# Text and image cross-attention in one kernel: TensorE's fp32 transpositions and products regrouped

### Which function is being tuned?

```python
q   = heads(x @ W_q);  k_t, v_t = heads(text @ W_k), heads(text @ W_v)
probs_t  = softmax(q @ k_t.T * 0.25)
text_out = probs_t @ v_t
k_ip, v_ip = heads(ip @ W_k_ip), heads(ip @ W_v_ip)
qsem  = l2norm(probs_t @ text)                  # per head, 512 channels
fused = q @ k_ip.T * 0.25 + 0.5 * (qsem @ l2norm(ip).T)
ip_out = (softmax(fused) * mask) @ v_ip
out = (text_out + ip_out) @ W_out + b_out + x
```

### Which lines change?

Three things change in the order of TensorE's instructions. In slots 4 and 9 the transposition of the maxima comes first in the slot, ahead of the piece. The transpositions of the head outputs come ahead of the products with the image values that are summed onto them: those of the third tile move from the piece TILE2 into the piece PIP, one slot earlier, to columns 256 to 511 of the shared bank, and those of the first two tiles to the start of TILES01. In the slots of K_TRANSPOSED and PIP the products come right behind the piece, ahead of the scores; in the slot of Q2 they come last, behind the transposed scores. ScalarE copies the turned maxima ahead of the image probabilities, and VectorE and ScalarE read the third tile from its new columns.

```diff
--- before.py
+++ after.py
@@ -57,6 +57,7 @@
 NM_AT = PARTS * QUAD
 DEPTH = PARTS * QUAD + 4
 STACK_DMAS = 2 * PARTS
+TILE2_AT = S
 
 Q01, Q2, K_ROWS, K_TRANSPOSED, VG, PIP, TILE2, TILES01, OUT0, OUT1 = range(10)
 PIECES = [(K_ROWS, 1), (K_TRANSPOSED, 1), (OUT1, -3), (Q01, 2), (PIP, -2), (TILE2, -2), (TILES01, -2),
@@ -392,6 +393,21 @@
 
                 for n, (stationary, moving) in enumerate(operands):
                     last = mm(dst, stationary, moving, start=n == 0, stop=n == len(operands) - 1)
+                return last
+
+            def head_outputs(b, m, at):
+
+                for q in range(QB):
+                    last = mm(sharedP[0:ROWS[m], at + q * P:at + (q + 1) * P],
+                              on[b % 2][:, q, m * P:m * P + ROWS[m]], ident[:], start=m != 1 and q == 0, stop=False,
+                              is_transpose=True, skip_group_check=True)
+                return last
+
+            def add_image_values(par, m, at):
+
+                for n, (half, p) in enumerate(((0, pipThi), (1, pipThi), (0, pipTlo))):
+                    last = mm(sharedP[0:ROWS[m], at:at + S], vbd[par][:, half, m * P:m * P + ROWS[m]], p[:],
+                              start=False, stop=n == 2, skip_group_check=True)
                 return last
 
             def bank_piece(piece, b):
@@ -442,24 +458,18 @@
                                   stop=k == KE - 1, skip_group_check=True)
                 elif piece == PIP:
                     pe.wait_ge(pip_done, b + 1)
+                    pe.wait_ge(on_done, b + 1)
                     for q in range(QB):
-                        last = tr(sharedP[0:H * N_IP, q * P:(q + 1) * P], pip[par][:, q, :], ident[:])
-                elif piece in (TILE2, TILES01):
-                    if piece == TILE2:
-                        pe.wait_ge(on_done, b + 1)
-                        pe.wait_ge(vbd_ready, b + 1)
-                    tiles = (0, 1) if piece == TILES01 else (2,)
-                    for m in tiles:
-                        for n, (half, p) in enumerate(((0, pipThi), (1, pipThi), (0, pipTlo))):
-                            mm(sharedP[0:ROWS[m], m % 2 * S:m % 2 * S + S],
-                               vbd[par][:, half, m * P:m * P + ROWS[m]], p[:],
-                               start=m == tiles[0] and n == 0, stop=False, skip_group_check=True)
-                    for m in tiles:
-                        for q in range(QB):
-                            at = m % 2 * S + q * P
-                            last = mm(sharedP[0:ROWS[m], at:at + P], on[par][:, q, m * P:m * P + ROWS[m]],
-                                      ident[:], start=False, stop=True, is_transpose=True,
-                                      skip_group_check=True)
+                        tr(sharedP[0:H * N_IP, q * P:(q + 1) * P], pip[par][:, q, :], ident[:])
+                    last = head_outputs(b, 2, TILE2_AT)
+                elif piece == TILE2:
+                    pe.wait_ge(vbd_ready, b + 1)
+                    last = add_image_values(par, 2, TILE2_AT)
+                elif piece == TILES01:
+                    for m in (0, 1):
+                        head_outputs(b, m, m * S)
+                    for m in (0, 1):
+                        last = add_image_values(par, m, m * S)
                 else:
                     q = piece - OUT0
                     rows = slice(q * P, (q + 1) * P)
@@ -526,9 +536,13 @@
                                   rhs[b % 2][:, PAIR_AT[u], h * ZW:h * ZW + YW], start=True, stop=True)
                 last.then_inc(y_mm, 1)
 
+            PRODUCTS_FIRST = (K_TRANSPOSED, PIP)
+
             for b in PASSES:
                 for s in range(UNITS):
                     piece, off = PIECES[s]
+                    if s % HALF == HALF - 1:
+                        max_transposes(b, s // HALF)
                     bank_piece(piece, b + off)
                     if b == -2 and s == 3:
                         ip_keys()
@@ -536,15 +550,13 @@
                         ip_values()
                     if b == -1 and s == 2:
                         ip_spread()
+                    if piece in PRODUCTS_FIRST:
+                        products(*unit(b, s - 7))
                     scores(*unit(b, s + 2))
-                    if s % HALF == HALF - 1:
-                        max_transposes(b, s // HALF)
-                        products(*unit(b, s - 7))
-                        if is_batch(b):
-                            pe.wait_ge(nmT_ready, 2 * b + s // HALF + 1)
-                        scores_transposed(*unit(b, s - 6))
-                    else:
-                        scores_transposed(*unit(b, s - 6))
+                    if s % HALF == HALF - 1 and is_batch(b):
+                        pe.wait_ge(nmT_ready, 2 * b + s // HALF + 1)
+                    scores_transposed(*unit(b, s - 6))
+                    if piece not in PRODUCTS_FIRST:
                         products(*unit(b, s - 7))
 
 
@@ -629,8 +641,8 @@
                 elif piece == PIP:
                     copy(pipThi[:], sharedP[0:H * N_IP, 0:S]).then_inc(pipT_high, 1)
                 elif piece == TILE2:
-                    copy(oThi[0:ROWS[2], 2, :], sharedP[0:ROWS[2], 0:S])
-                    copy(oTlo[0:ROWS[2], 2, :], sharedP[0:ROWS[2], 0:S]).then_inc(oT_done, 1)
+                    copy(oThi[0:ROWS[2], 2, :], sharedP[0:ROWS[2], TILE2_AT:TILE2_AT + S])
+                    copy(oTlo[0:ROWS[2], 2, :], sharedP[0:ROWS[2], TILE2_AT:TILE2_AT + S]).then_inc(oT_done, 1)
                 elif piece == TILES01:
                     copy(oThi[:, 0:2, :], sharedP[:, 0:2 * S].rearrange("p (m s) -> p m s", m=2)
                          ).then_inc(oT_done, 1)
@@ -696,10 +708,10 @@
             for b in PASSES:
                 for s in range(UNITS):
                     piece, off = PIECES[s]
+                    if s % HALF == HALF - 1:
+                        max_rows(b, s // HALF)
                     if piece in BEFORE_EXP:
                         bank_piece(piece, b + off)
-                    if s % HALF == HALF - 1:
-                        max_rows(b, s // HALF)
                     exp_unit(*unit(b, s + 1))
                     if s == 8:
                         roots(b - 1)
@@ -944,7 +956,7 @@
                                     oThi[:, 0:2, :].bitcast(f32), ALU.subtract).then_inc(bank_free, 1)
                 else:
                     dve.wait_ge(oT_done, 2 * b + 1)
-                    v.tensor_tensor(oThi[ROWS[2]:P, 2, :], sharedP[0:ROWS[2], 0:S],
+                    v.tensor_tensor(oThi[ROWS[2]:P, 2, :], sharedP[0:ROWS[2], TILE2_AT:TILE2_AT + S],
                                     oThi[0:ROWS[2], 2, :].bitcast(f32), ALU.subtract).then_inc(bank_free, 1)
 
             def output(b, q):
```

### What does the profiler show before the change?

The page is one execution under the profiler, slowest core; times in us unless marked ns, Lnnn a source line. Parts: engine busy times, 40 slices in busy tenths (PEclk is TensorE's granted clock), DMA queues, the critical chain, the costliest instruction groups (busy, mean ns, idle before and its releaser), DMA issues.

```text
span 915.8 us, 24636 instructions
## 1 busy us (share of the span) xinstructions
PE 872.9 (95%) x6698; PEld 843.0 (92%) x6698; DVE 736.6 (80%) x3880; ACT 708.5 (77%) x2637; POOL 491.5 (54%) x578
## 2 busy tenths in 40 slices
PE   4579999999999999999999999999999999999995
PEld 4468999999999999999999999999999999999984
DVE  3747888888888889888888888888888888888983
ACT  3268888888788888788888888788888788888851
POOL 1645665555566655555665555566655555664210
PEclk9879999999999999999999999999999999999996
DMA  7534544544445454445544544454455445544310
GB/s 261 145 74 118 134 136 131 144 123 123 134 130 139 129 142 131 126 120 138 135 138 135 143 120 120 125 144 134 135 139 133 125 121 136 138 108 108 92 53 29
DMA packets 71256, 116.48 MB, mean 127 GB/s; under 512 B 15360, under 2 KB 45520, under 8 KB 71120
## 3 DMA queue, kind: packets, MB, share of 16 engines
q1 hardware_dynamic: 70592, 114.75, 46.2%
q10 hardware_dynamic: 528, 0.17, 0.1%
HBM read 41.79 MB, written 10.81 MB: 57 GB/s over the span
## 4 chain that ended last, share of the span: by engine, by line
PE 91%; DVE 4%; ACT 3%; issue 1%; DMA 0%; DVEq 0%; ACTq 0%
PE yP L525 31%; PE sharedP L394 18%; PE stP L511 9%; PE scoresP L486 8%; PE sharedP L419 4%; PE sharedP L454 4%; PE sharedP L437 4%; PE sharedP L439 3%; PE sharedP L460 2%; PE sharedP L441 2%; PE sharedP L423 2%; PE stP L498 2%; ACT prob L657 1%; PE sharedP L429 1%; PE sharedP L446 1%
## 5 line engine op out<-in xcount | busy, mean ns | idle before, releaser
L525 PE MATMUL yP<-rhs,probT 116*128 116x138 f32 x2560 | 353.6, 280 | 0.0
L657 ACT ACTIVATE prob<-scoresP,nm 128x116 f32<-128x116 f32 x1280 | 351.8, 364 | 0.0
L525 PEld LDWEIGHTS yP<-rhs,probT 116*128 116x128 f32 x2560 | 323.7, 189 | 1.5
L842 DVE SCALAR_TENSOR_TENSOR yp<-yP,prob 128x116 f32<-128x116 f32 x1280 | 276.9, 271 | 13.0 <-PE yP L525 12.7
L809 DVE TENSOR_REDUCE nm<-scoresP 128x4 f32<-128x464 f32 x320 | 202.3, 633 | 57.5 <-PE scoresP L486 57.3
L673 ACT ACTIVATE probT<-stP 116x512 f32<-116x512 f32 x320 | 193.4, 604 | 15.9 <-PE stP L511 15.9
L486 PE MATMUL scoresP<-ks,qs 96*128 96x240 f32 x640 | 136.7, 295 | 10.1 <-ACT prob L657 10.1
L511 PE MATMUL stP<-qs,ks 100*116 100x256 f32 x640 | 138.6, 298 | 0.8 <-ACT probT L673 0.7
L1053 POOL TENSOR_TENSOR clo<-cT,cvhi 128x464 fp32r<-128x464 f32 x32 | 37.7, 1178 | 143.9 <-DVE fsh L908 133.1
L486 PEld LDWEIGHTS scoresP<-ks,qs 96*128 96x128 f32 x640 | 102.1, 192 | 13.0 <-ACT prob L657 9.2
L842 DVE DVE_READ_ACCUMULATOR yp<-yP,prob 128x1 f32 x1280 | 103.3, 81 | 0.0
(11 more groups left out here) (135 smaller groups left out, 1795.8 us busy)
## 6 DMA issues: line engine op xcount, KB each, us to landing
xT<-in_xt SPq DMA_DIRECT2D x32, 384.0 KB, 3.4
qs<-qhi SPq DMA_DIRECT2D x128, 96.0 KB, 2.6
ks<-kdhi SPq DMA_DIRECT2D x128, 90.0 KB, 2.1
xn_both<-in_x SPq DMA_DIRECT2D x32, 320.0 KB, 3.2
out_y<-y_both SPq DMA_DIRECT2D x32, 320.0 KB, 2.6
qs<-qhi SPq DMA_DIRECT2D x128, 64.0 KB, 2.0
cT<-in_ctxt SPq DMA_DIRECT2D x32, 240.0 KB, 3.7
ks<-kdhi SPq DMA_DIRECT2D x128, 60.0 KB, 2.0
```

The source lines that it names most:

```text
L525: last = mm(yP[u % 2][:, q, h * YW:(h + 1) * YW], probT[:, u % 2, h, q * P:(q + 1) * P], rhs[b % 2][:, PAIR_AT[u], h * ZW:h * ZW + YW], st ...
L657: last = nc.scalar.activation(prob[:, u, k, :], sc[:, k, 0:T], ACT.Exp, bias=nm[:, u // HALF, k // 2, k % 2, u % HALF:u % HALF + 1])
L842: last = v.scalar_tensor_tensor(yp[:, 2 * q + h, :], yP[u % 2][:, q, at:at + T], 1.0, prob[:, u, 2 * q + h, :], ALU.mult, ALU.mult, accum_ ...
```

### How long did it take before?

| | |
|---|---|
| median of 3 runs | 917.83 us (917.14 to 919.11) |
| the profiled execution | 917.71 us, its span 915.8 us |
| TensorE matmul busy | 872.9 us, 95% |
| TensorE weight loads busy | 843.0 us, 92% |
| VectorE busy | 736.6 us, 80% |
| ScalarE busy | 708.5 us, 77% |
| GpSimd busy | 491.5 us, 54% |
| mean granted clock of TensorE | 0.978 |
| one pass in the steady state, 431.40 to 457.80 | 26.40 us, granted clock 1.00 |

### What was predicted before the run?

TensorE, busy for 95% of the span, was taken to bound the kernel. 0.6 + 0.1 - 0.05 = 0.65 us a batch, over 30 full batches about 19 us, gave 937 us, range 924 to 944.

### What happened to the run time?

New time over old: 1.0309, so slower.

The changed kernel takes 946.71 us (median of 5 runs, 945.21 to 947.77) against 917.83 us: the ratio is 1.0309, with a 95% interval of 1.0297 to 1.0321. It is slower by 28.9 us, and more than forecast: the range ended at 944.

The account below looks back on a forecast made before the run.

Parts of the forecast that it names:

- A step from fp32 to fp32r is free here: TensorE, 12 to 8 steps a batch: by ends fp32r matmuls take 0.148 us each either way, so almost nothing is saved.
- 0.09 us a step: Strongest opposite case, TensorE: step cost real, 11.5 us given back, no wait appears, 906 us; faster by over 0.2%: 0.13.
- The maxima can't be turned earlier: Image-probability slot: turning must follow ScalarE's exponential reading stP; work ahead of it moves, so TensorE idles about 0.44 us.
- The step that failed: Slot after the image probabilities: stP, waiting on ScalarE's exponential, comes 0.6 us later than before, counted as 0.6 us a batch.
- the reason it gave: ScalarE's exponentials start about 0.5 us later because the image probabilities reach it later.
- a wait of 0.1 us a batch: Q2 slot: the other maxima may wait 0.1 us.
- the products beside K's transposition: Slot of K's transposition: the products next to it find their operand ready; no term in the sum.
- up to 0.05 us for the steps saved: TensorE, fp32 to fp32r steps cut from 12 to 8 a batch: saving put at 0 to 0.05 us a batch.

### Why the forecast had the side right and the size too small

Times in a batch are counted from one mark, the start of TensorE's products of slot 3. TILES01 is the piece of slot 6, the first two tiles of the head outputs.

**The main cause.** The change makes the kernel 28.9 us slower (946.71 us against 917.83), and a batch takes 27.36 us instead of 26.44, because ScalarE's copy of the transposed image probabilities (`pipThi`) starts 0.96 us later in every batch. VectorE takes the low part of the same values behind it, in the order of its queue, and at the end of that queue frees the shared bank, for which TensorE now stands 0.37 us in every batch ahead of TILES01. Of the 0.96 us the turning of the maxima at the head of slot 4 makes 0.77, and the third tile's head outputs, which now end the same piece, about 0.2. With the early turning of the maxima in slot 4 put alone into the kernel before, it took 940.91 us (copy 0.77 us late, batch 0.77 us longer); with the third tile's head outputs put back, 940.53 us (0.78 and 0.74); with the maxima turned behind the image probabilities and the rest of the change kept, 925.02 us; with slots 4 and 5 in their old order and the rest of the change kept, 919.42 us. Where TensorE waits at TILES01 in nearly every batch, which is so in the changed kernel and in the first two of these, the batch grew by what the copy was late, within 0.04 us. With the maxima turned behind the image probabilities it doesn't wait there, and that the copy was 0.22 us late and the batch 0.19 us longer is a coincidence. Beside the way through VectorE there is a second one through `stP`, which alone makes a batch 0.59 us longer: with VectorE's low part moved behind its multiplications, and the copy as late as in the changed kernel, the kernel took 935.70 us.

**A step from fp32 to fp32r is free here.** This step of the forecast held. It was read by setting starts against ends: the first fp32r matmul behind fp32 is recorded for 0.40 us instead of 0.31, and its successor starts 0.24 us behind it instead of 0.15, but eight of them take 1.17 to 1.19 us by ends whatever stands ahead. Between the scores of slot 0 and those of slot 3 the old order has three steps and the new one two, and both take 7.59 us; with two steps fewer a batch, slots 4 and 5 in their old order, the kernel took 919.42 us against 918.50 for the kernel before measured beside it, where 0.09 us a step would have given 5.8 us back. The Trainium skill, in "Perfetto Trace Analysis", section "Summary: the profiler window per engine type", says that TensorE's window runs from the start of the prefetch to an estimated end. By that rule a record's start isn't the start of the work, and the trace agrees: the step showed in starts (0.09 us) and not in the time.

**The maxima can't be turned earlier.** This step held as well, though the idle time was smaller than forecast. Their transposition writes `stP`, which ScalarE's exponential of slot 3 has to read first. The forecast said that TensorE would idle about 0.44 us ahead of them. They indeed began 1.46 us behind the mark, as they did in the old order (1.45), and the profile puts 11.7 us in 33 waits on it, 0.35 us each. What filled that time in the old order, the image probabilities' transposition and the scores, now came later.

**The step that failed: what the wait costs in the end.** The forecast took 0.6 us for slots 4 and 5, read from the transposed scores of slot 5, which wait for ScalarE's exponential of slot 4 to free `stP`. These start 4.37 us behind the mark instead of 3.79, 0.58 late, so that size was good. But the forecast ended there, as if TensorE had no other wait behind it. One slot later TILES01 needs the shared bank, which VectorE frees with the low part of the third tile. In the old order this ended at 452.47 and TILES01 began at 452.52, so the bank came just in time: a wait of nearly nothing is not slack. VectorE's queue from the low part of the image probabilities to that of the third tile takes 2.74 us in both kernels, so the 0.96 us came out at its end, and TILES01 began 0.94 us late, after a wait of 0.37 us that the forecast did not have. The Trainium skill states in "PSUM — Partial Sum Buffer", section "Engine vs sequencer instructions", that the queues of ScalarE and VectorE are strict FIFO. The trace agrees: VectorE stood 2.10 us ahead of this one low part with its multiplications behind it in the queue. With this low part moved behind them, and the rest of the change kept, the kernel took 935.70 us, the wait ahead of TILES01 was gone, and a batch was 0.33 us shorter.

**What is left without it, and for which reason.** The remaining 0.59 us a batch go through `stP`, as the forecast had it, but the reason it gave is not what decides. It said that ScalarE's exponentials start about 0.5 us later because the image probabilities reach ScalarE later. The exponential that frees `stP` did start 0.55 us later, 3.72 us behind the mark instead of 3.17. But it started 0.04 us behind the end of the transposed scores of slot 4 (0.16 before), and these ended 0.67 us late, 3.68 instead of 3.01, because the image probabilities and the scores no longer fill the time ahead of the maxima and come behind them, together with the third tile's head outputs. So TensorE's own lateness came last. ScalarE's queue, held by the late `pipThi`, would by the trace have let the exponential start only some 0.06 us earlier, and no run takes the two apart. That the reason given led to nearly the right size was partly luck.

**Smaller terms.** The forecast gave slot 9 a wait of 0.1 us a batch; none shows, as the exponential of slot 8 is done in time. It had the products beside K's transposition find their operand ready, which they do: they follow it without a gap. Both are kept in the kernel with the old slots 4 and 5, which lost 0.9 us in all. It also took off up to 0.05 us for the steps saved, which gave nothing. So of the 0.65 us forecast (0.6 + 0.1 - 0.05) the 0.6 came out as 0.59 and the other two as nothing; the missing term was the 0.33 us by which the way through VectorE ends later than the one through `stP`, and 0.59 + 0.33 is the 0.92 us measured.

**The rival for the missed part.** The scores of slot 4 come 1.9 us later in the changed order, and VectorE's row maxima wait on scores. That would have been a handy story for VectorE's lateness. With these scores put back ahead of the products, 0.9 us earlier, the kernel took 946.61 us, unchanged, and the row maxima started where they did: VectorE comes to them late in any case.

### What carries over to other kernels?

When an instruction is moved forward on the engine that bounds the kernel, look first at what releases it: if it was released just in time where it stood, it stays where it is in time, and what it is moved ahead of comes later. Then follow the first thing delayed through the in-order queues of the other engines, up to every later point where the bounding engine takes something from them, and not only to the first; a hand-over that was just in time before counts as a wait. A delay that is as large as what a batch loses is not the cause by that alone: look whether the bounding engine stands at a wait that leads back to it. To price a change of instruction kind from a trace, use a whole stretch between two equal points, not the distance of two starts.

### What did the runs show of the hardware?

On TensorE the change from fp32 to fp32r cost nothing that can be measured: 7.59 us in a stretch with three such steps and with two, and 26.45 against 26.44 us for a batch with ten and with twelve. An fp32r matmul behind an fp32 one only has its record drawn longer, 0.40 us instead of 0.31 for 320 columns. ScalarE's exponential started 0.04 us behind the end of the transposed scores where it waited for them (slot 8 of the kernel before, with ScalarE idle), and 0.09 us ahead of the recorded end of ScalarE's preceding instruction where its own queue held it (slot 4 of the kernel before); by these two distances it can be read which of two nearly equal releases came last.
